# Attention of a vision block: one image per two slots on TensorE row and column tiles, with the sums of the exponentials made in the layout of the contexts

### What is the reference?

```python
q = (x @ Wq + bq).reshape(B, S, NH, dh)      # B = 64, S = 65, NH = 8 heads, dh = 16, D = 128
k = (x @ Wk + bk).reshape(B, S, NH, dh)
v = (x @ Wv + bv).reshape(B, S, NH, dh)
scores = einsum('bqhd,bkhd->bhqk', q, k) / sqrt(dh)
attn = softmax(scores, axis=-1)
ctx = einsum('bhqk,bkhd->bqhd', attn, v).reshape(B, S, D)
sa = ctx @ Wo + bo
x = layernorm(x + sa, g1, beta1)
# then: expert by argmax of t @ Wg + bg, gelu MLP of that expert, second layernorm
```

### What does the change do?

A unit is now one image with all eight heads, over two slots. Scores of an image are two products on 64 rows each (heads 0 to 3 and 4 to 7), into two banks; k is kept in four copies, each scaled by a column that keeps one head of every four (head_rows), written by ScalarE. The same two banks then take the transposed exponentials. The context products have v as the stationary side: for each of four column strips of 32, two heads of 16 columns are accumulated, the other 16 columns being zero; a second set with ones in place of v makes the sums in the same layout. VectorE multiplies contexts by reciprocals of the sums straight into cxT, so that cx and its transposes are gone. The product with Wo moves from slot 3 to slot 0, the residual and the layer norm with it; the ranks of the tokens move to ps_a1 and to slots 5 and 6.

```diff
 # buffers
-        kT = sb("kT", [D, 2, R])
-        va = sb("va", [S, 2, GI, H * VW])
-        km = sb("km", [D, 2, UH, S])
-        e2 = sb("e2", [S, 2, UW])
-        cx = sb("cx", [S, 2, GI, D])
+        kT = sb("kT", [D, 2, HR, R])
+        va = sb("va", [S, 2, GI * 4, 2 * HT, DH2])
+        e2 = sb("e2", [S, 2, 2, SW])
+        v_one = sb("v_one", [S, 2 * HT, DH2])
+        head_rows = sb("head_rows", [D, HR])
+        rden = sb("rden", [D, S])
-        ps_s = ps("ps_s")
-        ps_e = ps("ps_e")
+        ps_h = ps("ps_h", 1024)
 # GpSimd
-            def masked_k(g, u, p):
-                upto(pool, s_s2p, UNITS, g, u - 1)
...
-                nc.gpsimd.tensor_tensor(km[:, u % 2, :, :], kv, mv, ALU.mult).then_inc(s_km, 1)
 # TensorE
+            def scores(g, b, pq):
...
+                upto(pe, s_cT, GI, g, b)
+                cols = slice(b * S, (b + 1) * S)
+                for t in range(2):
+                    rows = slice(64 * t, 64 * t + 64)
+                    mm = nc.tensor.matmul(ps_h[0:S, t * 512:t * 512 + SW].rearrange("p (r n) -> p r n", r=HR), qT[rows, pq, cols],
+                                          kT[rows, pq, :, cols], start=True, stop=True)
+                mm.then_inc(s_s2p, 1)
+            def exp_transposes(g, b):
+                upto(pe, s_s2, GI, g, b + 1)
+                upto(pe, s_e2, GI, g, b + 1)
+                for h in range(H):
+                    c0 = (h // 4) * 512 + (h % 4) * S
+                    mm = nc.tensor.transpose(ps_h[0:S, c0:c0 + S], e2[:, b % 2, h // 4, (h % 4) * S:(h % 4 + 1) * S], ident[0:S, 0:S])
                 mm.then_inc(s_eTp, 1)
+            def contexts(g, b, pq):
+                upto(pe, s_eT, GI, g, b + 1)
...
+                for c0 in (CX0, CX0 + S):
+                    for r in range(HT):
+                        for t in range(4):
+                            h = HT * t + r
+                            rows = va[:, pq, b * 4 + t, 2 * r:2 * r + 2, :] if c0 == CX0 else v_one[:, 2 * r:2 * r + 2, :]
+                            mm = nc.tensor.matmul(ps_h[32 * t:32 * t + 32, c0:c0 + S], rows.rearrange("p r n -> p (r n)"),
+                                                  eT[:, h // 4, (h % 4) * S:(h % 4 + 1) * S], start=(r == 0), stop=(r == HT - 1))
                 mm.then_inc(s_cp, 1)
 # TensorE, body
-                    if F2:
-                        scores(f2, slot, 1 - p)
+                    if F2 and slot % 2 == 0:
+                        scores(f2, slot // 2, 1 - p)
+                    if slot == 0 and F3:
+                        upto(pe, s_cT, GI, f3)
...
-                    if C_:
-                        exp_transposes(gc_, uc)
+                    if F2 and slot % 2 == 1:
+                        contexts(f2, slot // 2, 1 - p)
...
-                                mm = nc.tensor.transpose(ps_f[:, b * S:(b + 1) * S], cx[:, p, b, :], ident[0:S, 0:S])
...
-                    if C_:
-                        contexts(gc_, uc, pc)
+                    if F2 and slot % 2 == 0:
+                        exp_transposes(f2, slot // 2)
 # ScalarE
-                        copy(eT[:, uc % 2, :], ps_e[0:S, 0:UW], s_eT)
+                        copy(eT[:, :, :], ps_h[0:S, :].rearrange("p (a n) -> p a n", a=2)[:, :, 0:SW], s_eT)
-                            copy(kT[:, p, :], ps_f[:, 0:R], s_k)
+                            for r in range(HR):
+                                nc.scalar.activation(kT[:, p, r, :], ps_f[:, 0:R], ACT.Copy, scale=head_rows[:, r:r + 1]).then_inc(s_k, 1)
 # VectorE
+                    if F2 and slot % 2 == 1:
+                        b = slot // 2
+                        upto(dve, s_cp, GI, f2, b + 1)
...
+                        v.reciprocal(rden[:, :], ps_h[:, CX0 + S:CX0 + 2 * S]).then_inc(s_cr, 1)
+                        upto(dve, s_cr, GI, f2, b + 1)
+                        v.tensor_tensor(cxT[:, b * S:(b + 1) * S], ps_h[:, CX0:CX0 + S], rden[:, :], ALU.mult)\
+                            .then_inc(s_cT, 1)
```

More of the change, by code:

```diff
@@ L58, in vit_tower_kernel @@
     EPS = 1e-5
[L59 to L62, removed]
+    HT = H // 4
+    HR = H // 2
+    SW = (H // 2) * S
+    CX0 = SW
     T_SLOT = [2, 2, 2, 3, 3, 3, 3, 3]
@@ L67, in vit_tower_kernel @@
     X_AT = {0: ((0, 1, 1),), 2: ((0, 2, 0),), 3: ((0, 2, 1),), 4: ((1, 0, 0),), 5: ((1, 0, 1),), 7: ((1, 1, 0),)}
-    RANK0 = 300
-    XR = 4
+    XR = 3
     assert sum(T_SLOT) == STEPS and G % 2 == 0 and G >= 10
@@ L186, in vit_tower_kernel @@
         ps_f = ps("ps_f")
-        ps_s = ps("ps_s")
-        ps_e = ps("ps_e")
+        ps_h = ps("ps_h", 1024)
+        ps_s, ps_e = ps_h[:, 0:512], ps_h[:, 512:1024]
         s_ld = [sem(f"weights_loaded{k}") for k in range(8)]
@@ L202, in vit_tower_kernel @@
         s_wv2 = sem("wv_blocks_zeroed")
+        s_oe = sem("head_rows_ready")
         s_ldv = sem("wv_blocks_loaded")
@@ L269, in vit_tower_kernel @@
         s_eT = sem("exp_T")
[L270 to L273, removed]
+        s_cp = sem("context_and_sums_psum")
+        s_cr = sem("context_sum_recips")
         s_cT = sem("context_T")
@@ L320, in vit_tower_kernel @@
         zb = osb[:, 6:8, :].rearrange("p a n -> p (a n)").rearrange("p (a n) -> p a n", a=NR)
-        xtT = km[:, :, :, :].rearrange("p a h n -> p a (h n)")[:, :, 0:128]
+        xtT = kT[:, :, 0, 0:128]
         w1c = oxT[:, :, :].rearrange("p a n -> p (a n)")[:, 0:2 * W1C].rearrange("p (a n) -> p a n", a=2)
@@ L431, in vit_tower_kernel @@
         wk_nat = x_ring[0:DH, 0, DH:2 * DH]
-        wv2 = kT[:, 0, 0:2 * DH]
-        wout_raw = km[:, :, :, :].rearrange("p a h n -> p (a h n)")[:, 0:4 * D]
+        wv2 = kT[:, 0, 0, 0:2 * DH]
+        wout_raw = kT[:, 1, :, :].rearrange("p r n -> p (r n)")[:, 0:4 * D]
         wsl_nat = x_ring[0:M, 1, 0:DH]
@@ L813, in body @@
                 A1, F1, F2, F3, F4 = (on(i, k) for k in (1, 4, 5, 6, 7))
-                def masks(*units):
-                    if F2:
[L817 to L822, removed]
                 if F1:
@@ L846, in body @@
                                             ALU.add).then_inc(s_t, 1)
-                masks(6, 7)
                 if A1:
                     weights(g1, 0)
+                    weights(g1, 1)
                 if F4:
@@ L901, in patch_products @@
                         mm.then_inc(s_pt, 1)
[L903 to L906, removed]
+            def scores(g, b, pq):
+                if b == 0:
                     upto(pe, s_q, 1, g)
[L908 to L918, removed]
+                    upto(pe, s_k, HR, g)
+                upto(pe, s_cT, GI, g, b)
[4 more added lines that the diff above has]
+                                          kT[rows, pq, :, cols], start=True, stop=True)
@@ L925, in contexts @@
                     upto(pe, s_v2, 1, g)
[L926 to L930, removed]
+                if g == 0:
+                    pe.wait_ge(s_oe, 2)
+                for c0 in (CX0, CX0 + S):
[5 more added lines that the diff above has]
+                                                  eT[:, h // 4, (h % 4) * S:(h % 4 + 1) * S], start=(r == 0), stop=(r == HT - 1))
@@ L949, in body @@
                 for slot in range(8):
[L951 to L954, removed]
-                        scores(f2, slot, 1 - p)
+                    if F2 and slot % 2 == 0:
+                        scores(f2, slot // 2, 1 - p)
+                    if slot == 0 and F3:
+                        upto(pe, s_cT, GI, f3)
+                        upto(pe, s_gt, 1, f3 - 1)
+                        for b in range(GI):
+                            mm = nc.tensor.matmul(ps_f[0:S, b * D:(b + 1) * D], cxT[:, b * S:(b + 1) * S], wo_sb[:, :],
+                                                  start=True, stop=True)
+                        mm.then_inc(s_saP, 1)
                     if slot == 1 and A2:
@@ L962, in body @@
                         mm.then_inc(s_gp, 1)
[L963 to L968, removed]
                     if slot == 4:
@@ L983, in body @@
                         upto(pe, s_sub1, 2, g1 - 1)
+                        upto(pe, s_base, 1, i - 1 - 7)
                         for b in range(GI):
@@ L1002, in body @@
                             upto(pe, s_xa, 1, f1)
-                            upto(pe, s_gt, 1, f3 - 1)
+                            upto(pe, s_r3, 1, f3)
                             upto(pe, s_v2, 1, f1 - 1)
@@ L1018, in body @@
                             mm.then_inc(s_xnTp, 1)
[L1019 to L1025, removed]
-                                mm = nc.tensor.transpose(ps_f[:, b * S:(b + 1) * S], cx[:, p, b, :], ident[0:S, 0:S])
-                            mm.then_inc(s_cTp, 1)
                     if slot == 3:
@@ L1067, in body @@
                         if F1:
-                            upto(pe, s_k, 1, f1)
+                            upto(pe, s_k, HR, f1)
                             for b in range(GI):
@@ L1102, in body @@
                         token_outputs(g3, slot, 1 - p)
-                    if C_:
```

(103 more changed lines are left out.)

40 lines of the change are left out of this document (4 added, 36 removed).

### What did one profiled run look like?

One profiled execution on the slowest core, in us unless ns is written; L12 is line 12 of the kernel. 1 busy time (PEld: TensorE's weight loads), 2 busy tenths in 40 slices (PEclk: granted clock), 3 DMA queues, 4 the chain that ended last, 5 costly groups with the idle time before them and its releaser, 6 DMA issues.

```text
span 1015.9 us, 19986 instructions
## 1 busy us (share of the span) xinstructions
PE 878.4 (86%) x6474; PEld 748.1 (74%) x6475; DVE 668.8 (66%) x2334; ACT 502.8 (49%) x1059; POOL 408.2 (40%) x495
## 2 busy tenths in 40 slices
PE   2489888999999999999999999999898888478881
PEld 1377777878887888878788887878787766468770
DVE  7255565595969687786969687775745555446662
ACT  1235455565565555565565556443343232068770
POOL 7011011132334435352524434252433444448995
PEclk9679899999999998999999999997675765579996
DMA  8675244133140404133140400000000140024434
GB/s 183 156 172 121 47 95 101 39 64 78 25 99 10 107 2 106 34 75 66 42 96 12 106 2 12 1 13 1 12 1 11 46 158 5 15 60 54 54 47 102
DMA packets 75762, 61.66 MB, mean 61 GB/s; under 512 B 8120, under 2 KB 72348, under 8 KB 75484
## 3 DMA queue, kind: packets, MB, share of 16 engines
q1 hardware_dynamic: 64684, 54.58, 23.1%
q0 software_dynamic: 7808, 4.83, 3.7%
q10 hardware_dynamic: 3184, 1.14, 0.6%
HBM read 51.45 MB, written 11.75 MB: 62 GB/s over the span
## 4 chain that ended last, share of the span: by engine, by line
PE 44%; issue 17%; POOL 16%; DVE 16%; SPq 3%; ACT 2%; DMA 1%; POOLq 0%; DVEq 0%; ACTq 0%
PE ps_t L898 8%; PE ps_a L942 4%; POOL rows_by_expert L856 4%; PE ps_e L929 4%; PE ps_s L909 3%; DVE x_ring L1402 3%; POOL rs_m L531 3%; PE ps_a L1056 3%; PE ps_a L1038 3%; PE ps_a L973 3%; POOL km L809 2%; POOL rs_f L801 2%; PE ps_e L918 2%; PE ps_f L966 2%; POOL h_rows L526 2%
## 5 line engine op out<-in xcount | busy, mean ns | idle before, releaser
L898 PE MATMUL ps_t<-xd,w_tok 124*128 124x256 f32 x672 | 210.0, 434 | 19.5 <-DVE xd L1575 19.5
L898 PEld LDWEIGHTS ps_t<-xd,w_tok 124*128 124x128 f32 x672 | 126.7, 203 | 44.3 <-issue 20.2
L1189 ACT ACTIVATE eT<-ps_e 65x260 f32<-65x260 f32 x128 | 49.1, 383 | 186.7 <-PE ps_e L918 185.1
L1189 ACT ACTIVATE xd<-arena 28x896 f32<-28x896 f32 x96 | 106.5, 1115 | 30.2 <-DMA arena<-in_x 28.4
L1530 DVE RECIPROCAL rcx<-ps_e 65x4 f32<-65x4 f32 x128 | 22.4, 175 | 140.9 <-PE ps_e L929 140.2
L809 POOL TENSOR_TENSOR km<-kT,head_mask 128x260 f32<-128x260 f32 x128 | 79.6, 631 | 81.7 <-PE ps_s L909 81.4
L801 POOL TENSOR_TENSOR rs_f<-ve_f,mhalf 65x4 f32<-65x4 f32 x32 | 38.5, 1203 | 172.5 <-DVE ve_f L1392 172.5
L918 PEld LDWEIGHTS ps_e<-ident,e 65*65 65x65 f32 x512 | 54.9, 160 | 59.8 <-issue 51.0
L929 PE MATMUL ps_e<-va,eT 65*65 65x17 f32 x1024 | 90.2, 223 | 7.8 <-ACT eT L1189 7.6
L909 PE MATMUL ps_s<-km,qT 128*65 128x260 f32 x256 | 94.7, 456 | 2.4 <-POOL km L809 1.3
L929 PEld LDWEIGHTS ps_e<-va,eT 65*65 65x65 f32 x1024 | 83.0, 157 | 16.2 <-ACT eT L1189 11.8
(11 more groups left out here) (244 smaller groups left out, 1989.1 us busy)
## 6 DMA issues: line engine op xcount, KB each, us to landing
arena<-in_x SPq DMA_DIRECT2D x192, 196.0 KB
osb<-rows_by_expert SPq DMA_DIRECT2D x40, 66.0 KB, 1.9
h_rows<-h SPq DMA_DIRECT2D x16, 130.0 KB
out<-h_rows SPq DMA_DIRECT2D x1, 2080.0 KB, 8.3
arena<-in_L_ffn_W SPq DMA_DIRECT2D x1, 2048.0 KB, 8.4
arena<-in_L_tok_W SPq DMA_DIRECT2D x1, 1176.0 KB, 5.7
h_rows<-hT_all SPq DMA_DIRECT2D x2, 512.0 KB
rows_by_expert<-ts,pos_i POOLq DMA_INDIRECT x64, 2.2
```

Source lines behind the costliest of these rows:

```text
L898: mm = nc.tensor.matmul(ps_t[:, 0:GI * NPP], w_tok[0:KP, s, :], xd[0:KP, :, s, :], start=(s == 0), stop=(s == STEPS - 1))
L1189: nc.scalar.activation(dst, src, ACT.Copy).then_inc(s, 1)
```

### How long did it take before?

| | value |
|---|---|
| median of 3 runs | 1010.91 us (1010.55 to 1011.89) |
| the profiled execution's own time | 1017.64 us |
| its span in the profile | 1015.9 us |
| granted clock of TensorE, mean | 0.873 |
| PE busy | 878.4 us (86%), 6474 instructions |
| PEld (weight loads) busy | 748.1 us (74%) |
| DVE busy | 668.8 us (66%) |
| ACT busy | 502.8 us (49%) |
| POOL busy | 408.2 us (40%) |

### Faster or slower?

The edit cost 4.9% of the run time.

The changed kernel takes 1063.29 us (median of 4 runs, 1062.59 to 1065.38) against 1011.4 us before (4 runs, 1010.55 to 1024.05). The ratio of the means is 1.0486, with a 95% interval of 1.0402 to 1.057. It is slower by about 52 us. The profiled execution took 1065.38 us, with a span of 1063.5 us.

What follows compares the result with a forecast made beforehand. TensorE was taken as the bound. Savings of 1.6 us (scores), 0.4 us (context transposes) and 0.4 us (contexts), less 0.6 us for waits, gave 1.8 us a group, 29 us over sixteen groups: 982 us, between 930 and 1,075 us.

Steps and rivals of the forecast that it cites:

- TensorE sets the pace: Steady stretch: TensorE is busy for 142.6 of 150 us at a granted clock of 0.98, about 46 us a group.
- The scores: Attention scores as two 64-row halves: about 3.6 us a group instead of 5.2 if halves partly overlap, saving 1.6 us.
- the contexts: Context products on TensorE: 128 instructions of 65 columns, some 4.5 us a group instead of 4.95, saving 0.4 us.
- dropping the four context transposes: Four transposes of contexts a group go from TensorE, saving about 0.4 us; the 32 transposes of exponentials stay.
- four at a time: Context products overlapping fourfold would take 3.4 us a group, against 6.8 us two at a time and 13.7 us in sequence.
- 2.2 us of new waits and switches: TensorE, a group: scores wait for the previous image's division on shared banks; transposes ending the seventh slot have little work ahead.
- 2.2 us of old waits that go: TensorE's waits for VectorE's division and ScalarE's copy, 2.2 us a group before the change, were to disappear.
- a net of 0.6 us: TensorE's waits as a whole: 0.6 us a group more, subtracted from the savings.
- an engine that does not set the end: VectorE: its passes become fewer and wider, and it was not expected to set the end.
- The rival: Context products' four column tiles do not overlap: 8.8 us a group more, about 1,110 us in all; chance of slower 0.35.
- 1,060 us with faster narrow products: Same rival, with narrow tiles nearer 0.08 us each instead of 0.107 us: 1,060 us in all.

### Why was the prediction wrong?

The prediction said 982 us, faster by 29 us, within 930 to 1,075 us; the kernel takes 1063.29 us. The range holds the time, but by luck: the direction is wrong, and the reason it gave for a slower outcome is wrong too.

**Main cause.** TensorE was the bound before, busy for 44.2 of the 46.0 us that a group of four images takes. The change shortened its attention work, but gave it 4.2 us more idle time a group (6.05 instead of 1.87 us) in two places, and a lower clock behind one of them. The first place is the turn from the last slot to the first: the ranks of the tokens had moved to the seventh slot, ahead of the last image's division in VectorE's queue, and the division frees the banks that the next scores need. TensorE waited 1.5 us there, then 1.4 us for VectorE's copy of the gate logits. With the ranks and scatters put back alone the kernel took 1028.54 us, 34.8 us less. The second place is the fourth and the sixth slot: the context products stood early in TensorE's order, right behind the copy of the exponentials that ScalarE had yet to make, 2.0 us a group. With them issued later in those slots alone it took 1027.52 us, 35.8 us less. With both it took 1002.69 us; the period of a group went from 50.06 to 44.44 us, and the two gains of 2.99 and 2.73 us add up to nearly that. Of the first gain 1.31 us is idle time and 1.68 us busy time, at a clock of 0.98 instead of 0.93; of the second, 2.32 us is idle time. In the whole time the two moves together gave 60.6 us, some 10 us less than the sum of each alone, which is not explained. The first wait is one of shared banks: scores, transposed exponentials and contexts of an image use one pair, so that an image's division must end before the next image's scores begin. That is read from the trace, where the division releases the scores; no run gave the images separate banks.

**The terms of the sum.** "TensorE sets the pace" held: what delayed it showed in the time almost one for one. The scores were to save 1.6 us a group and the contexts 0.4 us; dropping the four context transposes, 0.4 us. With both places repaired TensorE is busy for 2.6 us less a group than before (41.58 against 44.15 us), against 2.4 us forecast. Part of that is the clock, 0.99 against 0.97: scaled by it, an estimate, the saving is some 1.7 us (42.8 less 41.2). So the work was right in direction and roughly in size. In the timeline of the changed kernel an image's 32 context products start at 510.01 us and the next work at 510.61 us, so a group takes 2.4 us, below even the 3.4 us that the forecast gave for four at a time. The scores take 0.66 us an image, against about 1.2 us for its two units before.

**The step that failed** is "I keep 2.2 us of new waits and switches", set against 2.2 us of old waits that go, and charged with a net of 0.6 us for which no working is given. The granted clock stood at nothing in the sum. The four waits that the changed kernel has instead measured 5.6 us a group, and idle time as a whole grew by 4.2 us; busy time was 2.4 us longer at the lower clock (44.01 us against the 41.58 us with both places repaired): 6.6 us in the place of 0.6. So the sum is 2.6 us less work, 2.4 us of work at the lower clock and 4.2 us of waits: 4.0 us a group, which is the measured 50.06 less 46.03 us. It holds for seven groups in the middle; from the first to the twelfth group the growth was 39.0 us, 3.5 us a step, of the 47.6 us by which the span grew. Another 5.4 us came in the last groups, which no run takes apart.

Where it was misread: the forecast looked for new waits in the attention's own chain, at the end of the seventh slot, where the wait for the exponentials is small (4.3 us in seven groups over all slots). It named the reuse of the banks, but not what now stands ahead of the division in VectorE's order: the rank operations moved from the fifth slot to the seventh, as the change states. In their new place one of them also takes 1.01 us instead of 0.18 us, beside GpSimd's multiplication. Nor did the forecast ask what TensorE has to do between ScalarE's copy and the context products in the fourth and the sixth slot. It took VectorE, busy for 79% of the stretch, as an engine that does not set the end; in the last two slots it works almost without a break (8.4 of the 8.8 us from 505.7 to 514.5 us). GpSimd also mattered: the scatters, which follow the ranks, delayed the next layer norm's root. With the ranks back but the scatters left last, the kernel took 1047.53 us, 15.8 of the 34.8 us; by the period of its shortest execution VectorE's order is 2.0 of the first place's 3.0 us a group. Both orders cost, and the exact shares are open.

**The rival** was that the four column strips would not overlap: 1,110 us, or 1,060 us with faster narrow products. The second figure is close to the measured time, but the mechanism is refuted: the products overlap, and are the change's gain. A time that fits is no evidence for its cause. The page "TensorEngine Tiling (Array Packing)" of the Trainium skill, section Tiling Modes, says that tiles execute weight loads and products in parallel; the trace agrees: the 32 took 0.60 us, where at the rate of the patch products beside them (six of 256 columns in 1.66 us) 32 times 65 columns in sequence would take an estimated 2.25 us.

What stays open: 1.8 us a group are still waited for the gate's copy with both moves. Issuing the product with Wo later took that wait away, but others came, the granted clock was lower, and no time was gained (1007.51 to 1025.35 us against 1002.69 us). Whether separate banks for each image would remove the first wait was not run.

### What carries over to other kernels?

When a change cuts a bound engine's work by sharing one buffer among stages, write down for each reuse what must end first and what stands ahead of that in the queue of the engine that does it; helpers moved aside to make room, here the ranks, count as much as the new stage. Put a consumer behind independent work that lasts longer than the copy it needs, and check both ends, since the next reuse of the buffer is then later. When several waits appear, repair each alone and then all together: gains that add are separate causes.

### What did the runs show of the hardware?

- An operation of VectorE on two small tiles in SBUF (rkb, 65x32) took 1.01 us instead of 0.18 us while GpSimd's multiplication ran (511.04 to 512.08 us); with the ranks in their old place it took 0.18 us again. The Trainium skill, page "SBUF — State Buffer", section "SBUF: two separate sides", says that the two engines share a port pair as an exclusive lock, held for a whole instruction, also against an operation of VectorE with two inputs in SBUF; the trace agrees, as GpSimd's multiplication had started 0.08 us earlier.
- The granted clock fell at the turn. In the changed kernel it was 1.00 from 511 to 513 us, 0.50 (1.2 GHz, the lower of the two levels) from 515 to 519 us and 1.00 again from 521 us on. TensorE had paused there for 1.54 us and, after the scores, for 1.12 us. The scores between the pauses already ran slowly (1.14 us); one turn earlier they took 0.66 us, and only the products behind the second pause were slow. Over 15 us the clock was 0.77 from 512 to 527 us, and 0.77 at the same kind of turn (443 to 458 us) with the contexts moved alone.
- Where a single pause of about 1.8 us was left at the turn, the clock fell at some turns only. The product with Wo, behind it, shows this (eight instructions): it took 1.94 us at all seven turns of the changed kernel, 1.06 to 1.68 us at those with the ranks and scatters back, and with both moves 1.06 us at six turns and 1.27 us at the seventh.
